# Graph-network layer and expert layer: transform in its own PSUM, aggregate signalled by halves, columns by component

## The diff under test

- The transform gets two PSUM banks of its own (`ps_lin`); the aggregate of group g waits for the copy of the aggregate before it, not for the copy of its update. The aggregate signals after each half, and ScalarE copies each half when it is signalled.
- TensorE takes the first radial product after the aggregate, and ScalarE makes `hidden` after the first half of its direction rows, right ahead of its copies of the aggregate.
- Both radial products are tiled: the first puts its two halves of 256 edges in partitions 0 to 63 and 64 to 127 of `ps_h`; the second contracts 64 rows at a time from either half of `hidden`, and takes the fifth path with a zero-padded weight over all 128 rows.
- The 256 columns of a row are stored as scalars and then the three vector components, 64 columns each (the order is made on the host, and undone there), so that the message's operations read and write runs of 64. They are grouped anew: two of three cross-product differences in one operation, the scalar and vector additions into one, the product with the fifth weight in two.
- In the routing, GpSimd scales the logits of a set before it takes the coefficients of the next, the last set of four groups is split in two, and the sum of the eight exponentials moves from one reduction on VectorE to three additions on GpSimd, waited for at a later step.

```diff
-        fc2 = sb("fc2", [MUL, 5 * MUL])
+        fc2 = sb("fc2", [P, 6 * MUL])
...
-        hidden = sb("hidden", [MUL, GR])
+        hidden = sb("hidden", [P, GR // 2])
...
-        msg = [sb(f"msg{h}", [P, GT, MUL, 4]) for h in range(2)]
-        tmp_a = sb("tmp_a", [P, GT, 3 * MUL])
-        tmp_b = sb("tmp_b", [P, GT, 3 * MUL])
-        tmp_c = sb("tmp_c", [P, GT, 3 * MUL])
-        tmp_d = sb("tmp_d", [P, GT, MUL])
-        tmp_e = sb("tmp_e", [P, GT, MUL])
-        tmp_f = sb("tmp_f", [P, GT, MUL])
-        tmp_g = sb("tmp_g", [P, GT, 3 * MUL])
-        tmp_h = sb("tmp_h", [P, GT, 3 * MUL])
+        msg = [sb(f"msg{h}", [P, GT, 4, MUL]) for h in range(2)]
+        tmp_c = sb("tmp_c", [P, GT, 3, MUL])
+        dot_part = sb("dot_part", [P, GT, MUL])
+        dot = sb("dot", [P, GT, MUL])
+        direct = sb("direct", [P, GT, 4, MUL])
+        turned = sb("turned_msg", [P, GT, 4, MUL])
         agg = sb("agg", [P, 2, GR])
         upd_row = writes.upd_row
-        zero = tmp_h[:].rearrange("p t c -> p (t c)")[:, :D]
-
-        ps_w = ps("ps_w", [P, GT, 512])
-        ps_h = ps("ps_h", [MUL, GR])
+        zero = turned[:, 0].rearrange("p j u -> p (j u)")
+
+        ps_w = ps("ps_w", [P, GT, 4 * MUL])
+        ps_w4 = ps("ps_w4", [P, GT // 2, 2, MUL])
+        ps_h = ps("ps_h", [P, 512])
         ps_agg = ps("ps_agg", [P, 2, GR])
-        ps_lin = ps_agg[:].rearrange("p b (t d) -> p (b t) d", d=D)
-        ps_lin_of = ps_lin.rearrange("p t (a c u) -> p t c a u", a=2, c=2)
+        ps_lin = ps("ps_lin", [P, GT, D])
...
-                nc.scalar.activation(hidden[:], ps_h[:], ACT.Silu, scale=8 ** -0.5).then_inc(hidden_ready, 1)
+                nc.scalar.activation(hidden[:], ps_h[:, :GR // 2], ACT.Silu, scale=8 ** -0.5).then_inc(hidden_ready, 1)
...
                 t = slice(a * GT, (a + 1) * GT)
@@ -555,17 +552,15 @@
                 store_rows(c, 0)
 
             def take_agg(g):
-                act.wait_ge(ps_agg_ready, g + 1)
                 if g:
                     act.wait_ge(ps_lin_ready, g)
-                nc.scalar.copy(agg[:, 0], ps_agg[:, 0])
-                nc.scalar.copy(agg[:, 1], ps_agg[:, 1]).then_inc(agg_ready, 1)
+                for c in range(2):
+                    act.wait_ge(ps_agg_ready, 2 * g + c + 1)
+                    nc.scalar.copy(agg[:, c], ps_agg[:, c]).then_inc(agg_ready, 1)
 
             def take_upd(g):
                 act.wait_ge(ps_lin_ready, g + 1)
-                nc.scalar.copy(rows[g][:, :, :MUL], ps_lin[:, :, :MUL])
-                nc.scalar.copy(rows[g][:, :, MUL:].rearrange("p t (u i) -> p t i u", i=3),
-                               ps_lin[:, :, MUL:].rearrange("p t (i u) -> p t i u", i=3)).then_inc(upd_ready, 1)
+                nc.scalar.copy(rows[g][:, :, :], ps_lin[:]).then_inc(upd_ready, 1)
...
@@ -585,12 +580,12 @@
             rows_by_direction(1, range(GT))
             for g in range(1, STEPS):
                 add_own_rows(2 * g)
-                radial_hidden(g + 1)
                 if g + 1 == STEPS:
                     add_own_rows(2 * g + 1)
                     store_rows(NC - 1, 1)
                 next_rows(g + 1)
                 rows_by_direction(g + 1, (0, 1))
+                radial_hidden(g + 1)
                 take_agg(g - 1)
                 if g + 1 < STEPS:
                     add_own_rows(2 * g + 1)
@@ -612,14 +607,22 @@
                 pe.wait_ge(emb_in[g % 2], 16 * (g // 2 + 1))
                 if g:
                     pe.wait_ge(hidden_ready, g)
-                nc.tensor.matmul(ps_h[:], fc1[:], emb[g % 2][:], start=True, stop=True).then_inc(ps_h_ready, 1)
+                for a in range(2):
+                    ins = nc.tensor.matmul(ps_h[a * MUL:(a + 1) * MUL, :GR // 2], fc1[:],
+                                           emb[g % 2][:, a * GR // 2:(a + 1) * GR // 2], start=True, stop=True)
+                ins.then_inc(ps_h_ready, 1)
...
             def radial_second(g):
                 pe.wait_ge(hidden_ready, g + 1)
                 if g:
                     pe.wait_ge(w_taken, g)
-                for t in range(GT):
-                    ins = nc.tensor.matmul(ps_w[:, t, :5 * MUL], hidden[:, t * P:(t + 1) * P], fc2[:],
+                for b in range(2):
+                    for a in range(2):
+                        own = slice(a * MUL, (a + 1) * MUL)
+                        nc.tensor.matmul(ps_w[:, 2 * a + b], hidden[own, b * P:(b + 1) * P], fc2[own, :4 * MUL],
+                                         start=True, stop=True)
+                for b in range(2):
+                    ins = nc.tensor.matmul(ps_w4[:, b], hidden[:, b * P:(b + 1) * P], fc2[:, 4 * MUL:],
                                            start=True, stop=True)
                 ins.then_inc(ps_w_ready, 1)
 
@@ -627,20 +630,21 @@
                 pe.wait_ge(msg_ready, g + 1)
                 pe.wait_ge(same_ready, g + 1)
                 if g:
-                    pe.wait_ge(upd_ready, g)
+                    pe.wait_ge(agg_ready, 2 * g)
                 for c in range(2):
                     for t in range(GT):
-                        ins = nc.tensor.matmul(ps_agg[:, c, t * P:], msg[g % 2][:, t].rearrange("p u j -> p (u j)")[:, c::2],
+                        ins = nc.tensor.matmul(ps_agg[:, c, t * P:], msg[g % 2][:, t].rearrange("p j u -> p (j u)")[:, c * P:(c + 1) * P],
                                                same[g % 2][t][:], start=t == 0, stop=t == GT - 1)
-                ins.then_inc(ps_agg_ready, 1)
+                    ins.then_inc(ps_agg_ready, 1)
 
             def transform(g):
-                pe.wait_ge(agg_ready, g + 1)
+                pe.wait_ge(agg_ready, 2 * g + 2)
+                if g:
+                    pe.wait_ge(upd_ready, g)
                 for t in range(GT):
                     for c in range(2):
-                        ins = nc.tensor.matmul(ps_lin_of[:, t, c], agg[:, c, t * P:(t + 1) * P],
-                                               lin[:, c].rearrange("p (a u) -> p a u", a=2),
-                                               start=True, stop=True)
+                        ins = nc.tensor.matmul(ps_lin[:, t, c * P:(c + 1) * P], agg[:, c, t * P:(t + 1) * P],
+                                               lin[:, c], start=True, stop=True)
                 ins.then_inc(ps_lin_ready, 1)
 
             pe.wait_ge(tables_in, 96)
@@ -652,9 +656,9 @@
             for g in range(EG):
                 if g + 1 < EG:
                     radial_second(g + 1)
+                aggregate(g)
                 if g + 2 < EG:
                     radial_first(g + 2)
-                aggregate(g)
                 transform(g)
...
@@ -734,7 +738,7 @@
                 h = g % 2
                 v.wait_ge(dst_in[h], 16 * (g // 2 + 1))
                 if g >= 2:
-                    v.wait_ge(ps_agg_ready, g - 1)
+                    v.wait_ge(ps_agg_ready, 2 * g - 2)
...
@@ -751,40 +755,40 @@
                 h = g % 2
                 v.wait_ge(y_ready, g + 1)
                 v.wait_ge(ps_w_ready, g + 1)
-                xs = y[h][:, :, :, :MUL]
-                xv = y[h][:, :, :, MUL:].rearrange("p t j (u i) -> p t j u i", i=3)
-
-                def vec(x):
-                    return x[:].rearrange("p t (u i) -> p t u i", i=3)
+                part = y[h][:].rearrange("p t j (k u) -> p t (j k) u", u=MUL)
+
+                def along(i, k):
+                    return 4 * (1 + i) + 1 + k
 
                 def w(n):
                     return ps_w[:, :, n * MUL:(n + 1) * MUL]
 
                 def w3(n):
-                    return w(n).unsqueeze(3).broadcast_to([P, GT, MUL, 3])
-
-                chain.mark(tt(tmp_d[:], xv[:, :, 1, :, 0], xv[:, :, 2, :, 1], ALU.add))
-                chain.mark(tt(tmp_e[:], xs[:, :, 0], w(0), ALU.mult))
-                chain.mark(tt(vec(tmp_b), xv[:, :, 0], w3(2), ALU.mult))
-                chain.mark(tt(vec(tmp_c), xs[:, :, 1:4].rearrange("p t j u -> p t u j"), w3(1), ALU.mult))
+                    return w(n).unsqueeze(2).broadcast_to([P, GT, 3, MUL])
+
+                chain.mark(tt(dot_part[:], part[:, :, along(0, 0)], part[:, :, along(1, 1)], ALU.add))
+                chain.mark(tt(direct[:, :, 0], part[:, :, 0], w(0), ALU.mult))
+                chain.mark(tt(direct[:, :, 1:], part[:, :, 1:4], w3(2), ALU.mult))
+                chain.mark(tt(tmp_c[:], part[:, :, 4::4], w3(1), ALU.mult))
                 chain.wait(3)
-                chain.mark(tt(tmp_f[:], tmp_d[:], xv[:, :, 3, :, 2], ALU.add))
-                for i in range(3):
-                    a, b = (i + 1) % 3, (i + 2) % 3
-                    chain.mark(tt(vec(tmp_a)[:, :, :, i], xv[:, :, b + 1, :, a], xv[:, :, a + 1, :, b],
-                                  ALU.subtract))
+                chain.mark(tt(dot[:], dot_part[:], part[:, :, along(2, 2)], ALU.add))
+                chain.mark(tt(turned[:, :, 1], part[:, :, along(2, 1)], part[:, :, along(1, 2)], ALU.subtract))
```

(104 more changed lines are left out.)

## The computation

```python
h = silu(edge_attr_8 @ fc_w1 / sqrt(8))
w = (h @ fc_w2 / sqrt(64)).reshape(-1, 5, 64)
s = node_features[:, :64][sender]
v = node_features[:, 64:].reshape(-1, 64, 3)[sender]
dot = einsum('eui,ei->eu', v, sh1)              # sh1: sqrt(3) * unit edge vector
crs = cross(v, sh1[:, None, :])
m0 = (w[:, 0] * s + w[:, 3] * dot * inv_sqrt3) * inv_sqrt2
m1 = (w[:, 1, :, None] * s[:, :, None] * sh1[:, None, :] + w[:, 2, :, None] * v
      + w[:, 4, :, None] * crs * inv_sqrt2) * inv_sqrt3
agg0, agg1 = segment_sum(m0), segment_sum(m1)   # over receiver, / 16
out0 = agg0 @ lin_w0 / sqrt(64)
out1 = einsum('nui,uv->nvi', agg1, lin_w1) / sqrt(64)
x = x + node_features + concat(out0, out1)      # node_features = layernorm(x)
...
logits = layernorm(x) @ gate_w + gate_b         # idx = argmax, prb = its softmax
y = relu(buf @ w1 + b1) @ w2 + b2               # per expert, tokens up to a capacity of 3125
x = x + y_of_token * prb * kept
```

## Where the time went without the edit

| | before |
|---|---|
| device time, median of 3 | 1401.55 us (1396.45 to 1402.06) |
| profiled execution, its own time / span | 1398.89 us / 1397.1 us |
| busy over the span: PE, DVE, ACT, POOL | 1191.4, 965.2, 938.4, 981.0 us |
| 0 to 250 us (edges beside node chunks): PE, DVE, ACT busy | 156.61, 230.00, 197.60 us, DMA share 0.89 |
| 250 to 358 us (edges alone): PE, DVE, ACT busy | 91.17, 87.49, 79.08 us, DMA share 0.46 |
| 358 to 482 us (routing): PE, DVE, ACT busy | 80.28, 92.08, 65.21 us, DMA share 0.66 |
| 482 to 1397 us (experts): PE, DVE, ACT busy | 863.36, 555.67, 596.54 us, granted clock 0.98 |

### Its profile

The page is one execution under the profiler, slowest core; times in us unless marked ns, Lnnn a source line. Parts: engine busy times, 40 slices in busy tenths (PEclk is TensorE's granted clock), DMA queues, the critical chain, the costliest instruction groups (busy, mean ns, idle before and its releaser), DMA issues.

```text
span 1397.1 us, 27350 instructions
## 1 busy us (share of the span) xinstructions
PE 1191.4 (85%) x8230; PEld 1063.5 (76%) x8230; DVE 965.2 (69%) x2129; ACT 938.4 (67%) x2127; POOL 981.0 (70%) x802
## 2 busy tenths in 40 slices
PE   2486678888696339999999999999999999999995
PEld 0243344555574229999999999999999999999995
DVE  7999998987376976557557555755755575556754
ACT  4788898876375346667677665766766776657773
POOL 7788768887576026767777767777776677768774
PEclk9977777999898579999999999999999999999998
DMA  9888996455796004424335233433533252233333
GB/s 327 236 282 265 280 218 186 74 74 62 204 294 233 10 17 117 91 45 98 58 48 115 45 45 46 110 45 50 111 48 45 46 114 45 45 46 53 55 54 40
DMA packets 131812, 153.06 MB, mean 110 GB/s; under 512 B 17218, under 2 KB 118658, under 8 KB 131606
## 3 DMA queue, kind: packets, MB, share of 16 engines
q0 software_dynamic: 51328, 64.07, 28.6%
q1 hardware_dynamic: 58758, 66.60, 14.7%
q10 hardware_dynamic: 21648, 21.49, 4.7%
HBM read 98.30 MB, written 53.81 MB: 109 GB/s over the span
## 4 chain that ended last, share of the span: by engine, by line
PE 51%; issue 5%; POOL 3%; ACT 2%; DMA 1%; DVE 0%; ACTq 0%; POOLq 0%; DVEq 0%
PE f_ps_y L1676 25%; PE f_ps_h L1664 23%; PE f_ps_x L1654 2%; DMA sg<-stat_rows,idx_now 1%; POOL out L1535 1%; POOL xg L1517 1%; POOL sg L1521 1%; ACT h_hi L1596 1%; ACT h_all L1597 1%; ACT f_xn L1581 0%; ACT y_all L1607 0%; ACT w_hi L1405 0%; POOL out L1556 0%; DVE h_lo L1718 0%; ACT idx_now L1566 0%
## 5 line engine op out<-in xcount | busy, mean ns | idle before, releaser
L1596 ACT ACTIVATE h_hi<-f_ps_h,c_b 128x384 fp32r<-128x384 f32 (+1 forms) x416 | 236.2, 568 | 266.0 <-PE f_ps_h L1664 265.9
L1718 DVE TENSOR_TENSOR h_lo<-h_all,h_hi 128x768 fp32r<-128x768 f32 (+1 forms) x208 | 184.2, 886 | 258.7 <-ACT h_all L1597 258.4
L1676 PE MATMUL f_ps_y<-w_hi,h_hi 128*128 128x256 f32 x1136 | 324.4, 286 | 0.3 <-DVE h_lo L1718 0.2
L1676 PE MATMUL f_ps_y<-w_lo,h_hi 128*128 128x256 f32 x1136 | 320.8, 282 | 0.0
L1676 PE MATMUL f_ps_y<-w_hi,h_lo 128*128 128x256 f32 x1136 | 320.4, 282 | 0.0
L1535 POOL DMA_INDIRECT out<-clean,put_now x156 | 256.4, 1644 | 58.2 <-issue 46.1
L1664 PE MATMUL f_ps_h<-x_hi,w_hi 128*128 128x384 f32 (+1 forms) x832 | 270.8, 325 | 9.5 <-issue 3.4
L1517 POOL DMA_INDIRECT xg<-out,idx_now x156 | 185.1, 1186 | 129.4 <-issue 121.4
L1664 PE MATMUL f_ps_h<-x_lo,w_hi 128*128 128x384 f32 (+1 forms) x832 | 268.0, 322 | 0.0
L1664 PE MATMUL f_ps_h<-x_hi,w_lo 128*128 128x384 f32 (+1 forms) x832 | 267.9, 322 | 0.0
L1597 ACT ACTIVATE h_all<-f_ps_h,c_b 128x384 f32<-128x384 f32 (+1 forms) x416 | 237.3, 571 | 0.0
(11 more groups left out here) (236 smaller groups left out, 2155.4 us busy)
## 6 DMA issues: line engine op xcount, KB each, us to landing
shared<-out SPq DMA_DIRECT2D x40, 512.0 KB, 5.5
w_raw<-in_w SPq DMA_DIRECT2D x16, 1024.0 KB
xin<-in_x SPq DMA_DIRECT2D x24, 512.0 KB, 6.8
out<-xin ACTq DMA_DIRECT2D x24, 512.0 KB, 5.1
shared<-in_x SPq DMA_DIRECT2D x16, 512.0 KB, 5.6
out<-shared ACTq DMA_DIRECT2D x16, 512.0 KB, 6.0
dst_row<-in_dst SPq DMA_DIRECT2D x20, 256.0 KB, 4.8
xg<-out,idx_now POOLq DMA_INDIRECT x156
```

Of the source, the lines that this page charges most:

```text
L1596: nc.scalar.activation(h_hi[:, f, :n * P], ps_h[:, f % SLOTS, :n * P], ACT.Relu, bias=b1[:, e, f:f + 1])
L1676: ins = nc.tensor.matmul(ps_y[:, i], x[:, f, i * P:(i + 1) * P], weights[s][:, w], start=i != 1 and f == 0 and n == 0, stop=f == KF - 1 an ...
L1718: tt(h_lo[:, pair, :n * P], h_all[j % 2][:, :, :n * P], h_hi[:, pair, :n * P].bitcast(F32), ALU.subtract).then_inc(h_lo_ready, 1)
```

## On the chip

Change in run time: -1.7%.

The changed kernel takes 1377.3 us (median of 4 runs, 1375.87 to 1379.51) against 1401.8 us before: ratio 0.9833, 95% interval 0.9803 to 0.9863. Its profiled execution took 1379.51 us with a span of 1377.7 us; before it was 1398.89 and 1397.1, 3 us under its kernel's median, while that of the changed kernel is the longest of its four. So the two traces show 19.4 us of the 24.5; where the other 5.1 us lie, the profiles don't show.

What follows compares the result with a forecast made beforehand. VectorE was taken to pace the first ten edge groups, a TensorE and ScalarE loop of 11.53 us the last. Savings 4.5 + 2.5 + 5 + 3.5 = 15.5, less a little for DMA, 14.5: 1387 us, range 1377 to 1396.

Steps and rivals of the forecast that it cites:

- this mechanism: Late edge groups: tiled products overlap, so the second radial product falls from 2.42 to 1.5 us, the first from 1.07 to 0.6.
- Its evidence: Sign given that tiled products overlap: 640 gate matmuls of 282 ns fill only 26.2 us.
- sized at 10.7 us: Late loop of TensorE and ScalarE: expected to go from 11.53 to 10.7 us, some 0.8 less.
- those for `hidden` and for the copies with their signals: Two terms of the late loop: about 0.6 us for `hidden`, 1.3 us for both copies and their signals.
- The late gain: Last six edge groups: some 0.8 us less a loop, about 4.5 us together.
- the halves would not pay: Aggregate's copies: signalling each half gains nothing, as `hidden` comes just ahead and waits for a product after the whole aggregate.
- The 0.6 us a group: Groups paced by VectorE: one addition for two and fewer, longer operations save about 0.6 us each, up to 8 over fourteen.
- the deduction for DMA: Groups paced by VectorE: only 5 of up to 8 us taken, since DMA, at 0.94, then begins to hold.
- The stage's end: End of the edge stage: last aggregate unhooked from the update's copy, and one shorter copy, give about 2.5 us.
- The reduction taken off VectorE: Routing: moving the reduction off VectorE gives 1.5 us.
- The 2 us at the logits: Routing, VectorE's 6.6 us wait for logits: a smaller last set and scaling out of the tail give about 2 us.
- The slower ending that was named: Products don't overlap, loop 12.2 us, ScalarE's rows over 1 us late in twenty groups: near 1411 us; slower by over 0.5%: 0.03.

## Afterwards

### Why the time fell by more than was forecast

The forecast was 1387 us, with a range from 1377 to 1396; the measured 1377.3 us lies at its very end. Its path was right, and several of its terms were not. In the two traces, which hold 19.4 us of the 24.5, the last five edge groups gave 8.4 us where 4.5 was counted, the groups before them 7.6 for 5, the end of the stage 2.6 for 2.5, and the routing nothing for 3.5. That the sum came no farther off is in part luck, as the miss in the routing went the other way.

1. **The main cause is that the tiled radial products overlap, in a stage whose late pace is TensorE's.** With columns by component and the shorter message (and the routing's changes and the one copy of the update), but TensorE and ScalarE as before, the kernel took 1393.1 us; with the tiled products, own banks and halves on top, in the old order, 1378.7 us; with the whole change 1377.3 us. So the message is worth 7 to 9 us of the 24.5 and the TensorE part the rest. Between the first and the second of these, of 1.27 us less in a late loop 1.07 is the two products. And with the products untiled in the otherwise changed kernel it took 1413.7 us, slower than the 1402 us before; in its late loops 1.9 us more is work and waits, and 1.5 us is the transform at a lower clock, so that not all of it is the price of the products. Tiled products with the transform still in the aggregate's banks were not run; in the late loop of the changed kernel the copy of the update is done 0.35 us before the aggregate starts, so the banks seem to count little there, which is argued and not shown.

   The forecast had this mechanism: second product 1.5 us (1.61 measured) and first 0.6 (0.65). Its evidence, 640 gate products of 282 ns in 26.2 us, doesn't show tiling by itself, since the 320 untiled transform products of 286 ns also fill only 42.0 us; the sign is 41 ns against 131 ns for each product of the same 128 columns. The Trainium skill, TensorEngine Tiling (Array Packing), Key Properties, says that different tiles can load weights and multiply in parallel; the trace agrees, four products of 64 x 256 take 1.06 us up to the next instruction where untiled ones take 0.49 us each.

2. **The loop was sized at 10.7 us and measured 10.10.** Of its terms these missed most: those for `hidden` and for the copies with their signals, 0.6 and 1.3 us, add to 1.9, and the trace has 1.45 us from the first product's end to the transform: `hidden` now covers 256 columns on 128 partitions and takes 0.38 us, where the old 512 on 64 took 0.59, and the copies run back to back. The aggregate's 4.41 us instead of 4.6 does the rest.

3. **The late gain was counted as 0.8 us over six groups, 4.5 us; it was 8.4 us over five.** Besides the loop's size, the forecast left out a stock of slack. While VectorE needs 11.12 us a group, TensorE's loop of 10.1 us lets it run ahead, and when VectorE's extra statistics end it goes on at its own 9.4 us for one to three groups before TensorE's 10.1 holds: 9.41, 9.89, 10.10 in this execution, 9.42, 9.41, 9.42, 9.64 in that of a kernel with the same edge stage. Before, with 11.68 against 11.53 us, there was hardly any such stock. The sum agrees: five times 1.43 us, 0.9 for the two groups at VectorE's pace, 0.4 from the clock, which took 2.0 us from the late groups before (12.31 and 12.77 in place of 11.53) and 1.6 after (11.73 in place of 10.10).

4. **That the halves would not pay was right in the loops, and not at the end.** The forecast said that ScalarE makes `hidden` ahead of its copies and waits for a product behind the whole aggregate. It does: 0.94 us idle, `hidden`, then both copies. With one signal for both halves the loop is 10.10 us as well, and the edge stage ends at 340.42 us, as with two (340.45). But the order is not what stands in the way: with the old order put back the time is 1378.7 us, the same. ScalarE then waits 1.13 us for the first product at another place and reaches the copies just as late, and the loop is 10.26 us, so that the new order is worth 0.16 us a loop at most. In the last two groups no `hidden` stands before the copies, and the halves shorten TensorE's wait from 1.22 to 0.68 us.

5. **The groups that VectorE paces gained 7.6 us where 5 was counted.** The 0.6 us a group was right (0.51 to 0.69 in eight of the first nine), and the deduction for DMA was wrong: its share rose from 0.94 to 0.98 of the stretch and held nothing back. But 1.1 of the 7.6 us is the clock: one aggregate before took 6.28 us in place of 4.61, and that distance is 12.77 us in place of 11.68. Why the operations are shorter was put too much on their number: with the old number of operations over the new columns a message takes 7.28 us, with the new 7.15, before 7.70. About three quarters came with the new order of the columns, from reading runs of 64 in place of every third column, 417 ns in place of 499 for the same addition of 256 elements, and from writing them in place of every fourth, 430 ns in place of 613 for the scalars' last addition. The Trainium skill, SBUF — State Buffer, section on the DMA port swizzle (Door 1), speaks of lines of 16 bytes and a penalty for each access that crosses to a new one; that is in line with this, and no run here varied the stride alone.

6. **The stage's end gave the 2.5 us forecast, not quite by its terms** (2.57 from the last message's first operation to the barrier). Up to the last aggregate it is 2.07 us less: the message is 0.55 shorter, which was not counted here, and the aggregate no longer waits 1.62 us for the update's copy, which was. From there to the last transform it is 0.49 less, by the halves that were counted as nothing. From the transform to the barrier it is 3.78 us after 3.79, so the single copy of the update brought nothing there; with one signal for both halves that piece is 3.37 us, and what holds the barrier for the rest was not traced.

7. **The routing gave nothing where 3.5 us was counted.** This is the step that failed outright. The reduction taken off VectorE brought its 1.5 us (ten table steps in 31.66 us instead of 33.17). The 2 us at the logits did not come: VectorE waits 7.1 us for them, before 6.6. The two half sets stand one after the other on GpSimd and take 7.9 us; with the last set whole it takes 5.6 us and the wait is 5.7 us. The forecast looked at the shorter power (1.67 instead of 2.93 us) and forgot the other operations of a set, which cost nearly the same for 8 columns as for 16. How much time the split costs is less sure, since the wait is 6.1 to 7.2 us over six kernels with the same routing, one execution each. A cost that was left out came on top: 0.4 us between the first reduction and the table. It is one copy of 8 columns on VectorE, which takes 0.58 us in place of 0.17. It ends at 440.90 us, with one of the three additions that moved to GpSimd (440.15 to 440.87), and it takes 0.57 or 0.58 us in all seven kernels that have these additions; no run varied it.

8. **The slower ending that was named had the right size for the loop, 12.2 us.** It was to come if the tiled products don't overlap; they do, so the untiled kernel stands in for it. Untiled, the loop's work is 12.0 us, but it measured 13.55, as the transform runs near half clock in each loop, and the kernel took 1413.7 us where 1411 was named. That the two times are near each other is luck: the delay of ScalarE's rows in all twenty groups, which the forecast added, is not there, as the first nine distances are only 2.1 us longer in all.

### What to carry to other kernels

Write down each engine's own loop for every stretch, not only the slowest: here, up to the fourteenth group, VectorE's 11.7 us hid TensorE's 11.53, and the shorter message alone brought only 0.15 us a group there; both had to fall together. Where a signal is made finer, look whether the engine that waits for it is free at that moment; here it was only in the last two groups. Splitting the last piece of a series helps only if the pieces' fixed costs are smaller than what the split saves. And work moved to another engine can slow a neighbour: look at the operations that now run beside it.

### What the runs showed of the hardware

- The granted clock (the share of TensorE's full speed that it was given) fell after short stretches of little work. In the kernel with untiled products TensorE did, between the aggregate at full clock and the transform, only a product over 8 rows of 1.07 us and nothing for 1.63 us, and the transform ran at 0.55 of full clock, 3.2 to 3.7 us instead of 2.05, in each loop from 255 us on; the transform before those, at 243.50 us with the same idle time, took 2.05, after an aggregate that was itself slow (6.56 us in place of 4.58). In the changed kernel, with 0.65 us of such a product and 1.45 us idle, it happened once among the late groups, and once in part (2.75 us) where the idle time was 2.48 us:

```profile
318.72 3.68 PE L646 MATMUL ps_lin<-lin,agg 128*128 128x128 f32 x16 [1.45 <-ACT agg L559]
```

```profile
318.70:322.30 3.60, 3.58 (x16) 3.41 (x16) 3.14 (x11) 2.35 (x6) 2.70 (x2) 0.53 0.54 65
```

  The clock has two levels, 1.2 and 2.4 GHz; 0.53 is nearly all at the lower one, and 3.68 is near twice 2.05. What stands ahead of the idle time makes a difference: with all of TensorE and ScalarE as before, and 1.62 us idle straight after the aggregate, no late transform was slow, and in the old order with tiled products, with 1.42 us idle, none either. In the former of these and in the kernel before it was an aggregate that was slow now and then, right behind the small product of 1.07 us and with no idle time between (before, clock 0.73 over the aggregate):

```profile
304.90:311.20 6.30, 6.30 (x17) 3.64 (x16) 6.30 (x12) 5.07 (x11) 5.39 (x4) 0.73 0.70 78
```

  Most loops with the same timeline kept the full clock. The Trainium skill, TensorE: Matmul & The Clock Gate, Part 1, says that "the default state is throttled, and activity releases the throttle"; the trace agrees in that the slow work follows idle time or the small product. Such falls may make part of the spread between executions of one kernel, which was not tested.
- The five short operations that GpSimd does ahead of the power take 0.20 to 0.22 us each on 8 columns and 0.20 to 0.24 on 16; the power takes 1.67 and 2.93 us.
- The same copy of 8 columns took VectorE 0.17 us alone and 0.58 us with an addition of 320 columns on GpSimd beside it, in each of seven kernels. The long scans ahead of it took 3.13 us with or without GpSimd's additions.
